# Softmax denominators by transposes and sums, sums of squares by accumulating activations, and a reordered prologue

**Profile.** How to read it: one execution, slowest core, us unless ns; L and a number is a source line. 1 busy time by engine, 2 the same in 40 slices (tenths; PEclk the granted TensorE clock), 3 DMA queues, 4 the chain that set the end, 5 groups by cost and what they waited for, 6 DMA issues and landing times. The chain is left out here.

```text
span 307.6 us, 4591 instructions; the slowest of 8 cores (306.1 to 307.6 us)
## 1 busy us (share of the span) xinstructions
PE 292.1 (95%) x1741; PEld 254.6 (83%) x1741; DVE 259.3 (84%) x403; ACT 192.7 (63%) x253; POOL 35.1 (11%) x60
## 2 busy tenths in 40 slices
PE   6969999999999999999999999999999999989991
PEld 5858887888888888888888888888888998969891
DVE  4597899879987998799879987998789669979795
ACT  2467977586768676867676757674767655414560
POOL 3571200020002000200020002000200000211122
PEclk9999999999999999999999999999999999999996
DMA  6850200200020002000200010000000000000011
GB/s 164 206 109 2 69 2 1 68 2 0 0 70 0 0 2 69 0 2 0 68 4 0 0 36 0 1 2 0 0 2 0 2 0 2 1 1 2 0 36 34
DMA packets 10022, 7.38 MB, mean 24 GB/s; under 512 B 3856, under 2 KB 9488, under 8 KB 10000
## 3 DMA queue, kind: packets, MB, share of 16 engines
q1 hardware_dynamic: 9728, 7.09, 8.7%
q10 hardware_dynamic: 272, 0.00, 0.0%
HBM read 6.56 MB, written 0.52 MB: 23 GB/s over the span
## 5 line engine op out<-in xcount | busy, mean ns | idle before, releaser
L398 ACT ACTIVATE p<-ps_s 128x1024 f32<-128x1024 f32 x64 | 65.8, 1028 | 63.1 <-PE ps_s L925 63.0
L555 DVE TENSOR_TENSOR p_lo<-p,p_hi 128x1024 fp32r<-128x1024 f32 x64 | 77.7, 1216 | 24.5 <-ACT p_hi L399 24.1
L399 ACT ACTIVATE p_hi<-ps_s 128x1024 fp32r<-128x1024 f32 x64 | 65.7, 1026 | 0.0
L940 PE MATMUL ps_out<-p_hi,v_lo 128*128 128x512 f32 (+1 forms) x144 | 55.2, 384 | 0.5 <-DVE p_lo L555 0.5
L940 PE MATMUL ps_out<-p_lo,v_hi 128*128 128x512 f32 (+1 forms) x144 | 53.6, 372 | 0.0
L925 PE MATMUL ps_s<-qT_hi,kT_lo 128*128 128x512 f32 (+1 forms) x144 | 53.3, 370 | 0.0
L940 PE MATMUL ps_out<-p_hi,v_hi 128*128 128x512 f32 (+1 forms) x144 | 53.3, 370 | 0.0
L925 PE MATMUL ps_s<-qT_hi,kT_hi 128*128 128x512 f32 (+1 forms) x144 | 53.1, 368 | 0.0
L925 PE MATMUL ps_s<-qT_lo,kT_hi 128*128 128x512 f32 (+1 forms) x144 | 53.1, 368 | 0.0
L566 DVE TENSOR_TENSOR sum_a<-sum_a,p 128x1024 f32<-128x1024 f32 x28 | 34.1, 1218 | 0.0
L925 PEld LDWEIGHTS ps_s<-qT_lo,kT_hi 128*128 128x128 f32 x144 | 27.2, 189 | 5.0
(11 more groups left out here) (163 smaller groups left out, 547.5 us busy)
## 6 DMA issues: line engine op xcount, KB each, us to landing
wq_raw<-in_L_attn_Wq_dram SPq DMA_DIRECT2D x8, 256.0 KB, 3.6
wo_raw<-in_L_attn_Wout_dram SPq DMA_DIRECT2D x8, 256.0 KB, 2.8
x_own<-in_L_attn_x_dram SPq DMA_DIRECT2D x2, 256.0 KB, 3.5
x_other<-in_L_attn_x_dram SPq DMA_DIRECT2D x2, 256.0 KB, 4.2
out_dram<-y SPq DMA_DIRECT2D x4, 128.0 KB, 1.7
wkv_raw<-in_L_attn_Wkv_dram SPq DMA_DIRECT2D x1, 256.0 KB, 5.9
wi_gate<-in_L_ffn_w_gate_dram SPq DMA_DIRECT2D x1, 256.0 KB, 5.5
wi_up<-in_L_ffn_w_up_dram SPq DMA_DIRECT2D x1, 256.0 KB, 6.3
```

The costliest lines, as they stand in the source:

```text
L398: act.activation(p32[n % NB][:, :], ps_s[n % 2][:, :], ACT.Exp, scale=SCALE)
L399: act.activation(p_hi[n % NB][:, :], ps_s[n % 2][:, :], ACT.Exp, scale=SCALE).then_inc(p_hi_done, 1)
L555: nc.vector.tensor_tensor(p_lo[n % NB][:, :], p32[n % NB][:, :], p_hi[n % NB][:, :], ALU.subtract).then_inc(p_lo_done, 1)
L940: ins = pe.matmul(ps_out[:, q], v[a][:, t, :], (p_hi, p_lo)[w][n % NB][:, j * (W // per):(j + 1) * (W // per)], start=(t == 0 and m == 0), ...
```

**Starting point.**

- time: 309.66 us median of 3 (309.31 to 310.47)
- profiled execution: 309.4 us; span of its slowest core 307.6 us
- TensorE matmul busy: 292.1 us (95%)
- VectorE busy: 259.3 us (84%)
- ScalarE busy: 192.7 us (63%)
- GpSimd busy: 35.1 us (11%)
- granted TensorE clock, cores: 0.992 to 0.997

**Reference program.**

```python
# x: (4, 1024, 256); 16 heads of 128, one shared k and v
xn = layernorm(x, g_norm)
q = xn @ Wq                                   # 256 -> 2048
k, v = split(xn @ Wkv)                        # 256 -> 128, 128
q, k = l2norm(q * 16) * 4, l2norm(k) * 4
attn = softmax(einsum('bhid,bjd->bhij', q, k))
out = layernorm(merge(attn @ v) @ Wout, g_out)
x = layernorm(x + out)
h = silu(x @ w_gate * s_gate) * (x @ w_up * s_up)       # int8 weights, 256 -> 1024
x = layernorm(x + h @ w_down * s_down)
```

**Patch.** The denominators' matmuls with a matrix of ones become PE transposes of the summed exponentials, 128 columns per tile, that VectorE then sums and inverts. Those of the even head move from step 5 to step 3, ahead of the q transposes, which wait for the sums. The sums of squares of q are written by ScalarE's Square activations themselves (eight of 128 columns), in place of one Square of 1024 columns and a VectorE reduction. VectorE's split of the weights wq moves from step 0 to step 5. In the prologue the high half of the second wq block is made after the four x blocks, and VectorE normalises the last x blocks earlier.

```diff
-    AT_Q, AT_DEN_ODD, AT_Y_ODD, AT_QT, AT_DEN_EVEN, AT_Y_EVEN = 0, 1, 2, 4, 5, 6
+    AT_Q, AT_DEN_ODD, AT_Y_ODD, AT_DEN_EVEN, AT_QT, AT_Y_EVEN = 0, 1, 2, 3, 4, 6
...
         def den_ps(e):
             start = 0 if e < WHOLE else OWN
-            return ps_aux[:, start:start + 2 * len(tiles(e))].rearrange("p (t n) -> p t n", n=2)
+            return ps_aux[:, start:start + P * len(tiles(e))].rearrange("p (t n) -> p t n", n=P)
...
             def q_evac(k, ps):
                 act.wait_ge(q_mm, k + 1)
-                for hd in range(1 if k else 2):
-                    act.activation(q_units(q_sq, k, hd), q_units(ps, k, hd), ACT.Square).then_inc(q_squared, 1)
+                if k >= 1:
+                    act.wait_ge(q_rnorm, q_step(k - 1))
+                for hd in range(2):
+                    for t in range(HT):
+                        i = 2 * t + hd
+                        ins = act.activation(q_sq[:, i * DH:(i + 1) * DH], ps[:, i * DH:(i + 1) * DH], ACT.Square, accum_out=sumsq[:, i:i + 1])
+                    if hd == 1 or k == 0:
+                        ins.then_inc(q_sum, 1)
                 act.activation(q32[:, :], ps[:, :], ACT.Copy).then_inc(q_copied, 1)
...
             x_evac(1)
-            wq_split(1)
             q_evac(0, ps_s[1])
...
             x_evac(3)
+            wq_split(1)
...
-            def q_norm_sum(k, hd=1):
-                dve.wait_ge(q_squared, q_step(k, hd))
-                if k >= 1:
-                    dve.wait_ge(q_rnorm, q_step(k - 1))
-                nc.vector.tensor_reduce(q_sums(sumsq, k, hd), q_units(q_sq, k, hd), AX.X, ALU.add).then_inc(q_sum, 1)
...
-                nc.vector.reciprocal(rden[:, e % 2, ts.start:ts.stop], den_ps(e)[:, :, 0]).then_inc(den_inv, 1)
+                nc.vector.tensor_reduce(den[:, e % 2, ts.start:ts.stop], den_ps(e), AX.X, ALU.add).then_inc(den_sum, 1)
+                dve.wait_ge(den_sum, e + 1)
+                nc.vector.reciprocal(rden[:, e % 2, ts.start:ts.stop], den[:, e % 2, ts.start:ts.stop]).then_inc(den_inv, 1)
...
-            for hd in range(2):
-                q_norm_sum(0, hd)
-            for g in range(2, NT // PT):
-                x_apply(g)
+            x_apply(2)
+            x_apply(3)
             q_norm(0, 0)
...
-                    if s == 0:
-                        if k >= 1:
-                            out_split(2 * k - 1)
-                        q_norm_sum(k + 1)
+                    if s == 0 and k >= 1:
+                        out_split(2 * k - 1)
...
                     if s == 0:
                         sum_unit(2 * k, 2)
-                        if k + 2 < PAIRS:
-                            wq_split(k + 2)
...
                         sum_unit(2 * k + 1, 3)
                         sum_fold(2 * k + 1)
+                        if k + 2 < PAIRS:
+                            wq_split(k + 2)
...
-                    ins = pe.matmul(den_ps(e)[:, i], p_sum[e % 2][:, i * P:(i + 1) * P], ones[:, :], start=True, stop=True)
+                    ins = pe.transpose(den_ps(e)[:, i], p_sum[e % 2][:, i * P:(i + 1) * P], ident[:, :])
...
-                    if s == AT_QT:
+                    if s == AT_DEN_EVEN:
                         if k >= 1:
                             pe.wait_ge(y_added, 2 * k)
+                        else:
+                            pe.wait_ge(q_copied, k + 2)
+                        denominators(2 * k)
+                    if s == AT_QT:
+                        pe.wait_ge(den_sum, 2 * k + 1)
                         for hd in range(2):
                             q_transpose(k + 1, hd, ps_aux[:, hd * OWN:(hd + 1) * OWN])
-                    if s == AT_DEN_EVEN:
+                    if s == AT_Y_EVEN:
                         pe.wait_ge(qt_lo, 2 * k + 4)
-                        denominators(2 * k)
-                    if s == AT_Y_EVEN:
                         project(2 * k)
```

More of the change, by code:

```diff
@@ L73, in bass_mqa_postln_swiglu_core @@
         ident = sb("ident", [P, P], F32)
-        ones = sb("ones", [P, 2], F32)
         half_neg = sb("half_neg", [P, NT], F32)
@@ L105, in bass_mqa_postln_swiglu_core @@
         p_sum = [sb(f"p_sum{i}", [P, OWN], F32) for i in range(2)]
+        den = sb("den", [P, 2, HT], F32)
         rden = sb("rden", [P, 2, HT], F32)
@@ L150, in bass_mqa_postln_swiglu_core @@
         kt_mm, kt_hi, kt_lo = map(sem, ("kt_mm", "kt_hi", "kt_lo"))
-        q_mm, q_squared, q_copied, q_sum, q_eps_added, q_rnorm, q_normed = map(
-            sem, ("q_mm", "q_squared", "q_copied", "q_sum", "q_eps_added", "q_rnorm", "q_normed"))
+        q_mm, q_copied, q_sum, q_eps_added, q_rnorm, q_normed = map(
+            sem, ("q_mm", "q_copied", "q_sum", "q_eps_added", "q_rnorm", "q_normed"))
         qt_mm, qt_hi, qt_lo = map(sem, ("qt_mm", "qt_hi", "qt_lo"))
@@ L156, in bass_mqa_postln_swiglu_core @@
         a_done, p_summed = map(sem, ("a_done", "p_summed"))
-        den_mm, den_inv, ot_hi, ot_lo, y_mm, y_added = map(
-            sem, ("den_mm", "den_inv", "ot_hi", "ot_lo", "y_mm", "y_added"))
+        den_mm, den_sum, den_inv, ot_hi, ot_lo, y_mm, y_added = map(
+            sem, ("den_mm", "den_sum", "den_inv", "ot_hi", "ot_lo", "y_mm", "y_added"))
         post_step, post_mv, post_eps, post_rstd, x2_done = map(
@@ L167, in bass_mqa_postln_swiglu_core @@
         y_stats = [sem(f"y_stats{t}") for t in range(HT)]
-        CONSTS, F_DMAS, F_CASTS = 7, 6, 6
+        CONSTS, F_DMAS, F_CASTS = 6, 6, 6
         AT_START, AT_X, AT_KEYS, AT_NORM, AT_TURN = 11, (2, 4), 2, 8, 2
@@ L277, in _ @@
             nc.gpsimd.memset(ident[:, :], 0.0).then_inc(const_ready, 1)
-            nc.gpsimd.memset(ones[:, :], 1.0).then_inc(const_ready, 1)
             nc.gpsimd.memset(half_neg[:, :], -0.5).then_inc(const_ready, 1)
```

**Effect.** Change in run time: +1.2%.

The changed kernel takes 314.44 us (median of 4 runs, 313.68 to 315.4) against 310.07 us for the kernel before in the same series: ratio 1.0124, 95% interval 1.0077 to 1.0171. The predicted time was 315 us.

A forecast was written before the change was run, and what follows sets the result against it. TensorE, busy 95% of the span, was taken to set the pace. About +6 us over six pairs, -0.5 us in the first pair, +1 us in the tail and -1 us in the prologue led to 315 us, range 307 to 324.

The forecast's parts named there:

- TensorE saves 0.8 us per pair: Pair loop: four transposes (about 0.5 us) replace eight matmuls (0.95 us), saving 0.4 us per four-tile item, 0.8 us per pair.
- The squares delay the exponentials, and nearly the whole delay becomes a TensorE wait in step 3: Pair loop: step-0 exponentials come 0.7 to 2.6 us later, likeliest 1.7 us, and TensorE waits nearly that long in step 3.
- The sum per pair: Six pairs with this y_add: a wait of 1.7 us or more, less 0.8 us saved, about +1.0 us each.
- Sum in, wq's split out, which is even: VectorE behind its wait for the exponentials: wq's split (0.7 us) leaves, a 0.7 us denominator sum comes, no net change.
- The tail, +1 us: Tail: each denominator gains a sum and a semaphore on VectorE, about +1 us.
- The prologue, -1 us: Prologue: ScalarE no longer idles 4.30 us for wq's second load, eight squares per head pair spend most: about -1 us.
- The first pair, -0.5 us: First pair of the loop: saves about 0.5 us.

**Why the prediction was right in its total and in part wrong in its terms.**

The main cause of the 4.4 us is that ScalarE's eight accumulating Squares take 2.01 us where one 1024-wide Square held it for 0.92 us, which puts the step-0 exponentials 1.09 us later in every pair; VectorE, which works without a gap behind those exponentials, then ends its addition to `acc_y` later, and TensorE, which sets the pace, cannot begin the denominators in step 3 before that. With the sums of squares put back alone, everything else of the change kept, the kernel took 306.43 us instead of 314.44 us, and 1.5% less than the kernel before. The second part is 1.9 us in the tail, from VectorE's new sums of the denominators: with the old denominators in the last five items alone the kernel took 312.54 us.

- **TensorE saves 0.8 us per pair: right.** With the squares put back a pair takes 29.96 us against 30.75 us before, 0.79 us less, with about 0.2 us of wait for `acc_y` left in it.
- **The squares delay the exponentials, and nearly the whole delay becomes a TensorE wait in step 3, for `acc_y`: right in kind, and the term that was mis-sized.** The prediction said 1.7 us in the likeliest case (0.7 to 2.6); it was 1.09 us. A 128-wide Square with its accumulator read came every 0.25 us, near the low end of the 0.2 to 0.45 us given. The reason given for the high estimate, a large fixed part, did not follow from its rows: two 512-wide copies took 1.09 us, hardly more than the 1.03 us of one 1024-wide Square (and by its own figures the low end of the delay is 8 x 0.2 - 1.03 = 0.6 us). The Trainium skill, "ScalarE: Activation LUTs", section "What ACT_TABLE_LOAD costs", gives an activation with immediate scale and bias 186 ns + 0.833 ns per element, overlapping the next by about 93 ns; an estimate from it for 128 elements is 293 ns, every 200 ns. The trace agrees with the first (the median of 56 of them is 292 ns), and its 250 ns from start to start holds the accumulator read besides.
- **The sum per pair.** In step 3 TensorE passed 1.3 us later than its own work would have let it (the 1.09 us, 0.13 us by which VectorE's chain to `acc_y` got longer, and less than 0.1 us besides), and its own work fell by 0.9 us: +0.35 us per pair, where the prediction had 1.7 less 0.8 and a little more, +1.0 us. Six pairs gave 2.1 us instead of 6 us.
- **What the prediction passed over on this path.** It followed only the end of VectorE's unbroken chain, and not the reciprocal of the odd head's denominators inside it, which the projection of step 2 needs. TensorE waited there first, 0.92 to 0.95 us in each of the six pairs on core 0, and only 0.2 us were left to wait in step 3. That moved the wait and not the time. With the old denominators put back throughout and the Squares kept (312.82 us) the wait for the reciprocal was gone, and step 3 still began just behind the end of `acc_y` (103.34 against 103.28 us); with the squares put back it did so too.
- **"Sum in, wq's split out, which is even": nearly.** From p_lo to the end of `acc_y` VectorE takes 7.72 us against 7.59 us before, with the squares put back 7.73 us.
- **The tail, +1 us: too small.** It was 1.9 us. Each half item adds a 0.42 us sum and a second step before the reciprocal to a VectorE chain that TensorE already waited for, and the whole item 0.7 us; the waits in the tail of one core were 0.41, 1.32, 1.32 and 1.83 us, and with the old denominators there 0.65, 0.49 and 1.41 us. That makes about 1.5 us on the four cores whose clock stayed up. On the other four the granted clock fell to 0.57 to 0.59 in a stretch of 4 us behind these waits, and the tail took another 0.7 to 0.9 us; the prediction had no such term.
- **The prologue, -1 us: not seen. The first pair, -0.5 us: wrong, it was +0.14 us.** The 4.30 us for which ScalarE waited for wq's second load was read from the slowest core. Cores 2 and 4 of the same run waited 3.40 and 2.62 us for it, cores 0, 3, 5 and 7 at most 1.33 us and core 1 not at all: it waited 2.44 us for TensorE's q projection (3.04 us with the change), and its first pair began at 27.6 us in both kernels. With the change the first pair began at 27.4 to 28.3 us on five cores, and at 29.3 to 29.7 us on cores 0, 2 and 4, whose granted clock was 0.63 to 0.69 between 8 and 12 us; the profiled run before had no such fall there. The first pair kept its saved work but got a new wait of 1.02 us for the summed exponentials (`p_sum`). That is the late Squares again: with the squares put back the first pair took 28.02 us, 1.0 us less than before.

The prediction had 4 us too much in the pairs and nearly 3 us too little in tail, prologue and first pair, and these errors nearly cancel. That 315 us met 314.44 us is in good part luck; the path was foreseen, the sizes were not.

Measured with the accumulating Squares alone added to the kernel before, the time was 319.03 us, more than with the whole change. In that kernel the denominators of the even head stay behind the q transposes, and TensorE waited 0.31 us for the reciprocal in each of the five middle pairs. Each of these lost 0.68 us and the first pair 2.7 us in the median, and the slowest core of the profiled run reached its first pair 3.8 us later than the median core, behind a drop of its clock. How much of the difference the reordered prologue alone made was not tried.

**What to carry to other kernels.**

Splitting one wide activation into narrow accumulating ones takes a reduction off one engine and puts more than a doubled time on the other (0.92 to 2.01 us here); here it did not pay, because the exponentials of the critical chain were queued behind it. An engine with 63% busy time can still hold the path at the one step where its next result is awaited, and a chain on a third engine should be followed through each of its outputs. The longest wait of a table need not be the one that sets the time: 0.92 us for the reciprocal came first, but the end of `acc_y` held TensorE in any case. A wait seen on the slowest core should be looked for on the others before a gain is booked on it, and a point in the timeline that moves by over a microsecond from core to core needs more than one profiled run.

**What the runs showed of the hardware.**

- An activation with an accumulator output appears as two instructions, ACTIVATE (0.27 to 0.34 us for 128 columns) and ACTIVATION_READ_ACCUMULATOR (0.19 to 0.28 us), overlapping, 0.25 us per pair of them. The Trainium skill, "VectorE: DVE Perf Modes", section "Two Vector instructions with no wait between them", says of VectorE that an operation which also writes out its accumulator is two instructions, and this case's trace shows the same of ScalarE.
- Eight matmuls with a two-column moving operand (0.95 us; the program's four fp32 products, which the profile shows as eight) cost nearly as much as eight 128-column transposes (1.03 us), and half as many transposes do the same denominators, so 0.4 us is saved per item. Four transposes of p_sum took 0.60 us.
- A wait of TensorE of 1.99 us, with one of 1.26 us behind it, was followed by 4 us at a granted clock of 0.50, the lower of the two levels (1.2 of 2.4 GHz), and 4 us at 0.65; one of 1.00 us by stretches at 0.76 and 0.82. On core 0 of the same run a wait of 1.02 us at the same place brought no such fall, and its first pair took 30.20 us where that of core 2 took 31.73 us. In the tail of the changed kernel waits of 1.32 and 1.83 us a few microseconds apart were followed by a stretch of 4 us at 0.57 to 0.59 on four cores and by no fall on the other four.
